# Attention and expert layers on one core: paired PSUM banks for VectorE, and inverse square roots, residual norm, half of the rotations and the expert bias on GpSimd

### What does this kernel compute?

```python
x = x + retention(_layernorm(x))          # layer 0; group norm inside
x = x + ffn(_layernorm(x))
x = x + scan(_layernorm(x))               # layer 1; H_proj = (H - mean) / (sqrt(var) + 1e-6)
x = x + ffn(_layernorm(x))

def ffn(x):
    h = x + attention(layer_norm(x, ln1_w, ln1_b), w_qkv, b_qkv, w_o, b_o)
    return h + moe_ff(layer_norm(h, ln2_w, ln2_b), w_gate, w1, b1, w2, b2)

def moe_ff(t):                            # per token
    tw, ti = top_k(softmax(t @ w_gate), 2);  tw = tw / sum(tw)
    for e in range(8):
        we = sum(where(ti == e, tw, 0))
        out += we[:, None] * (gelu(t @ w1[e] + b1[e]) @ w2[e] + b2[e])
```

### Which lines change?

Four things are changed together. VectorE's three single PSUM banks become two slots of two banks: a `max` cell now fills both halves of one slot and one VectorE reduce gives both maxima, and other pairs (`r_pair`, `s_psi`, `s_phi`) are joined likewise. The bank that the experts' second product had to itself is given up; its two halves go through ScalarE's ring and ScalarE copies them in two pieces. GpSimd takes over all inverse square roots (a power of -0.5 and one Newton round), the residual's norm, three of the six passes of each rotation and back-rotation in the second component, and the experts' output bias, which was a weighted sum by TensorE and VectorE and is now a row of 128 more columns beside each expert's weights. Finally `BURST`, the offset of the attention cells in a quarter of a run, goes from 0.28 to 0.16, and the expert weights get four slots in place of three. Cut to its core:

```diff
-WROW = 3 * NHID + HC
-W_SLOTS = 3
+WROW = 3 * NHID + HC + C
+W_SLOTS = 4
...
-BURST = 0.28
+BURST = 0.16
...
-        bank = [ctx.enter_context(nc.psum_tensor(f"bank{i}", [P, T], F32)) for i in range(8)]
-        X, O = bank[6], bank[7]
+        bank = [ctx.enter_context(nc.psum_tensor(f"bank{i}", [P, T], F32)) for i in range(4)]
+        two_banks = [ctx.enter_context(nc.psum_tensor(f"two{i}", [P, 2 * T], F32)) for i in range(2)]
+        X = bank[3]
         act_ring = Ring(bank[0:3])
-        dve_ring = Ring(bank[3:6])
+        dve_ring = Ring(two_banks)
...
-                for g in (2 * half, 2 * half + 1):
-                    rows = head_rows(g)
-                    pe.matmul(for_dve("max", n, t, qt, g)[:], Qs[rows, t % 2, P * qt:P * (qt + 1)],
-                              Km[rows, t % 2, :], start=True, stop=True).then_inc(dve_filled, 1)
+                dst = for_dve("max", n, t, qt, half)
+                for i in range(2):
+                    rows = head_rows(2 * half + i)
+                    last = pe.matmul(dst[:, T * i:T * (i + 1)], Qs[rows, t % 2, P * qt:P * (qt + 1)],
+                                     Km[rows, t % 2, :], start=True, stop=True)
+                last.then_inc(dve_filled, 1)
...
-            def g_weT(r):
-                pe.wait_ge(g_we, r + 1)
-                dst = for_dve("g_weT", r)
-                for tt in range(TT):
-                    last = pe.transpose(dst[0:NE, P * tt:P * (tt + 1)], we[:, r % 2, tt, :], ident[:])
-                last.then_inc(dve_filled, 1)
-
-            def g_bias(r):
-                pe.wait_ge(dve_freed, dve_ring.count("g_weT", r))
-                by_token(for_dve("g_bias", r), weT, b2[:]).then_inc(dve_filled, 1)
...
-                    if tile:
-                        pe.wait_ge(y_kept, tile)
-                at = P * h
+                dst = for_act("out", m, s, h)
                 for c in range(HC):
                     w2 = w_rows[:, tile % W_SLOTS, 2 * NHID + P * c:2 * NHID + P * (c + 1)].bitcast(F32)
-                    last = pe.matmul(O[:, at:at + P], hid[:, tile % 2, c, P * h:P * (h + 1)], w2,
+                    last = pe.matmul(dst[:, 0:P], hid[:, tile % 2, c, P * h:P * (h + 1)], w2,
                                      start=(c == 0), stop=(c == HC - 1))
-                if h == HALVES - 1:
-                    last.then_inc(m_out, 1)
+                last.then_inc(act_filled, 1)
...
             def output(m, s, h):
-                if h < HALVES - 1:
-                    return
                 tile = TILES * m + s
-                act.wait_ge(m_out, tile + 1)
-                if tile:
+                src = filled("out", m, s, h)[:, 0:C]
+                if h == 0 and tile:
                     act.wait_ge(y_out, 16 * tile)
-                act.copy(y_sb[:], O[:, 0:TILE]).then_inc(y_kept, 1)
+                act.copy(y_sb[:, C * h:C * (h + 1)], src).then_inc(act_freed, 1)
...
-            def newton_rsqrt(v, tmp1, y):
-                link(dve.tensor_scalar(y.bitcast(I32), v.bitcast(I32), 1, None, ALU.logical_shift_right))
-                link(dve.tensor_scalar(y.bitcast(I32), y.bitcast(I32), -1.0, RSQRT_MAGIC, ALU.mult, ALU.add))
-                for _ in range(3):
-                    link(dve.tensor_tensor(tmp1, y, y, ALU.mult))
-                    link(dve.scalar_tensor_tensor(tmp1, tmp1, 0.5, v, ALU.mult, ALU.mult))
-                    link(dve.scalar_tensor_tensor(y, tmp1, -1.5, y, ALU.add, ALU.mult))
...
             def r_newton(n):
-                v, t1, y = r_small[:, 0, 0:TT], r_small[:, 1, 0:TT], r_small[:, 2, 0:TT]
-                link(dve.tensor_scalar(v, r_mv[:, 0:TT, 1], EPS, None, ALU.add))
-                newton_rsqrt(v, t1, y)
+                dve.tensor_scalar(r_small[:, 0, 0:TT], r_mv[:, 0:TT, 1], EPS, None, ALU.add).then_inc(r_var, 1)
 
             def r_normal(n):
+                dve.wait_ge(r_root, 2 * n + 1)
                 normal(z_r, x[:, slot_of(n)], r_mv, r_small[:, 2, :]).then_inc(r_normed, 1)
...
             def s_rot(n, i):
                 if i == 0:
-                    dve.wait_ge(dve_freed, dve_ring.count("s_psi", n, 1))
+                    dve.wait_ge(dve_freed, dve_ring.count("s_psi", n))
                     dve.tensor_tensor(tmp[0], U[0], cos_t[:], ALU.mult)
                     link(dve.tensor_tensor(tmp[1], U[1], sin_t[:], ALU.mult))
                     link(dve.tensor_tensor(rot[0], tmp[0], tmp[1], ALU.add))
+
+            def s_scan(n, i):
+                if i == 1:
+                    dve.wait_ge(s_rot_in, scans(n) + 1)
+                scan = dve.tensor_tensor_scan(W[i], rate[:].broadcast_to([P, T]), rot[i], 0.0, ALU.mult, ALU.add)
+                if i == 0:
+                    link(scan)
                 else:
-                    dve.tensor_tensor(W[0], U[1], cos_t[:], ALU.mult)
-                    link(dve.tensor_tensor(W[1], U[0], sin_t[:], ALU.mult))
-                    link(dve.tensor_tensor(rot[1], W[0], W[1], ALU.subtract))
-
-            def s_scan(n, i):
-                link(dve.tensor_tensor_scan(W[i], rate[:].broadcast_to([P, T]), rot[i], 0.0, ALU.mult, ALU.add))
+                    scan.then_inc(s_summed, 1)
+                    dve.wait_ge(s_summed, scans(n) + 1)
...
             def f_normal(n, i):
                 y = f_small[:, 2, :]
                 if i == 0:
+                    dve.wait_ge(f_root, n + 1)
                     normal(zn_t, x[:, slot_of(n)], f_mv, y[:, TT:2 * TT]).then_inc(f_normed, 1)
-                else:
-                    normal(z[:, n % 2], x[:, slot_of(n)], f_mv, y).then_inc(z_done, 1)
...
             def row_max(n, t, qt, half):
-                for g in (2 * half, 2 * half + 1):
-                    col = HR * g + MAX_ROW
-                    dve.tensor_reduce(neg_max[:, t % 2, qt, col:col + 1], filled("max", n, t, qt, g)[:],
-                                      AX_X, ALU.max, negate=True).then_inc(dve_freed, 1)
+                cols = slice(2 * HR * half + MAX_ROW, 2 * HR * (half + 1), HR)
+                dve.tensor_reduce(neg_max[:, t % 2, qt, cols],
+                                  filled("max", n, t, qt, half)[:].rearrange("p (g k) -> p g k", g=2),
+                                  AX_X, ALU.max, negate=True).then_inc(dve_freed, 1)
...
-                for k, weight in enumerate((first, second)):
-                    last = dve.tensor_tensor(part[:, k], hot[:, k, mine, :],
-                                             weight.unsqueeze(2).broadcast_to([P, TT, NE]), ALU.mult)
-                link(last)
-                dve.tensor_tensor(we[:, r % 2], part[:, 0], part[:, 1], ALU.add).then_inc(g_we, 1)
-
-            def g_weT(r):
-                dve.tensor_copy(weT, filled("g_weT", r)[0:NE, :]).then_inc(dve_freed, 1)
-
-            def g_bias(r):
-                xf = x[:, slot_of(r)].rearrange("p t c -> p (t c)")
-                dve.wait_ge(a_xh, r + 1)
-                dve.tensor_tensor(xf, filled("g_bias", r)[:], xf, ALU.add).then_inc(dve_freed, 1)
...
         def pool_program(pool):
+            steps = [0]
+
+            def link(ins):
+                steps[0] += 1
+                ins.then_inc(pool_step, 1)
+                pool.wait_ge(pool_step, steps[0])
+
+            def rsqrt(small, width, done):
+                v, t1, y = (small[:, i, 0:width] for i in range(3))
+                link(pool.tensor_tensor(y, v, neg_half[:, 0:width], ALU.pow))
+                link(pool.tensor_tensor(t1, y, y, ALU.mult))
+                link(pool.tensor_tensor(t1, t1, v, ALU.mult))
+                link(pool.tensor_scalar(t1, t1, -0.5, 1.5, ALU.mult, ALU.add))
+                pool.tensor_tensor(y, y, t1, ALU.mult).then_inc(done, 1)
+
+            def r_newton(n):
+                pool.wait_ge(r_var, 2 * n + 1 - retentions(n))
+                rsqrt(r_small, TT, r_root)
+
+            def r_gn(n, i):
+                if i == 2:
+                    pool.wait_ge(dve_freed, dve_ring.count("r_gn", n, 2))
+                    rsqrt(r_small, NG, r_root)
+
+            def s_newton(n):
+                pool.wait_ge(r_var, 2 * n + 2 - retentions(n))
+                rsqrt(r_small, 2 * TT, r_root)
+
+            def f_newton(n):
+                pool.wait_ge(f_var, n + 1)
+                rsqrt(f_small, 2 * TT, f_root)
+
+            def g_newton(r):
+                pool.wait_ge(g_var, r + 1)
+                rsqrt(m_small, TT, g_root)
+
             def r_q(n):
                 pool.wait_ge(r_q_hi, retentions(n) + 1)
                 pool.tensor_tensor(qk_r_lo[:, 0, :], q_r, qk_r_hi[:, 0, :].bitcast(F32),
                                    ALU.subtract).then_inc(r_q_lo, 1)
 
+            def s_rot(n, i):
+                if i == 1:
+                    pool.wait_ge(dve_freed, dve_ring.count("s_psi", n))
+                    pool.tensor_tensor(rot_p[0], U[1], cos_t[:], ALU.mult)
+                    link(pool.tensor_tensor(rot_p[1], U[0], sin_t[:], ALU.mult))
```

(103 more changed lines are left out.)

80 lines of the change are left out of this document (34 added, 46 removed).

### Where does the old version spend its time?

One profiled execution on the slowest core, in us unless ns is written; L12 is line 12 of the kernel. 1 busy time (PEld: TensorE's weight loads), 2 busy tenths in 40 slices (PEclk: granted clock), 3 DMA queues, 4 the chain that ended last, 5 costly groups with the idle time before them and its releaser, 6 DMA issues.

```text
span 4415.6 us, 69125 instructions
## 1 busy us (share of the span) xinstructions
PE 3688.6 (84%) x25264; PEld 2274.9 (52%) x25264; DVE 2981.5 (68%) x8577; ACT 2531.6 (57%) x4739; POOL 1051.6 (24%) x1108
## 2 busy tenths in 40 slices
PE   4878898888888888888888988989898888888865
PEld 3444465545545455455554645555455445445544
DVE  5666666676777776767767676666766777877521
ACT  1434565665566565565655566555666666666642
POOL 0001113122141412213132221412214141322233
PEclk8777898999999898898988889888898999989987
DMA  4000122222222221222222222211222222222234
GB/s 154 1 1 9 56 71 70 66 72 67 66 79 76 76 74 60 77 73 71 80 65 73 65 74 69 83 61 59 73 65 81 70 75 76 69 78 76 89 96 149
DMA packets 212798, 314.28 MB, mean 71 GB/s; under 512 B 23912, under 2 KB 169456, under 8 KB 212336
## 3 DMA queue, kind: packets, MB, share of 16 engines
q0 software_dynamic: 50944, 222.84, 15.6%
q1 hardware_dynamic: 161520, 87.01, 6.8%
HBM read 249.21 MB, written 62.67 MB: 71 GB/s over the span
## 4 chain that ended last, share of the span: by engine, by line
PE 53%; DVE 26%; ACT 12%; issue 4%; POOL 3%; DMA 2%; POOLq 0%; DVEq 0%; ACTq 0%
PE bank L719 11%; DVE neg_max L1198 10%; PE bank L801 9%; PE bank L707 8%; ACT hid L913 4%; PE bank L688 3%; ACT probs L878 3%; POOL y_g L1394 2%; PE bank L541 2%; ACT L913 2%; PE bank L536 2%; PE bank L633 1%; PE bank L566 1%; PE bank L591 1%; PE bank L610 1%
## 5 line engine op out<-in xcount | busy, mean ns | idle before, releaser
L1198 DVE TENSOR_REDUCE neg_max<-bank 128x1 fp32r<-128x512 f32 x2048 | 1311.0, 683 | 514.5 <-PE bank L688 506.8
L878 ACT ACTIVATE probs<-bank 128x512 f32<-128x512 f32 x2048 | 1102.8, 599 | 505.1 <-PE bank L707 493.8
L688 PE MATMUL bank<-Km,Qs 32*128 32x512 f32 x2048 | 688.7, 532 | 160.2 <-DVE neg_max L1198 129.8
L707 PE MATMUL bank<-Qs,Km 32*128 32x512 f32 x2048 | 615.2, 521 | 126.5 <-ACT Qs L872 95.8
L719 PE MATMUL bank<-probs,val 128*32 128x512 f32 x4096 | 663.4, 725 | 1.2 <-ACT probs L878 1.2
L801 PEld LDWEIGHTS bank<-w_rows,hid 128*128 128x128 f32 x3840 | 542.7, 217 | 235.0 <-issue 195.9
L801 PE MATMUL bank<-w_rows,hid 128*128 128x128 f32 x3840 | 602.4, 307 | 5.1 <-ACT hid L913 2.9
L1377 POOL DMA_INDIRECT w_rows<-all_w,w_row_of x240 | 228.6, 952 | 944.0 <-PE bank L801 919.6
L707 PEld LDWEIGHTS bank<-Qs,Km 32*128 32x128 f32 x2048 | 232.8, 191 | 394.8 <-ACT probs L878 158.9
L913 ACT ACTIVATE hid<-bank,w_rows 128x256 f32<-128x256 f32 x960 | 375.6, 481 | 98.7 <-PE bank L789 95.0
L688 PEld LDWEIGHTS bank<-Km,Qs 32*128 32x128 f32 x2048 | 266.4, 194 | 249.1 <-DVE neg_max L1198 205.3
(11 more groups left out here) (270 smaller groups left out, 5671.0 us busy)
## 6 DMA issues: line engine op xcount, KB each, us to landing
xg<-xs SPq DMA_DIRECT2D x240, 128.0 KB, 5.0
ys<-y_sb SPq DMA_DIRECT2D x240, 128.0 KB
x<-in_x SPq DMA_DIRECT2D x16, 256.0 KB, 5.4
xs<-tn,row_of POOLq DMA_INDIRECT x256
y_g<-ys,row_of POOLq DMA_INDIRECT x256
out<-x SPq DMA_DIRECT2D x16, 256.0 KB, 2.4
xs<-x SPq DMA_DIRECT2D x4, 960.0 KB, 14.3
w_rows<-all_w,w_row_of POOLq DMA_INDIRECT x240, 5.2
```

What stands on the lines that cost most here:

```text
L688: pe.matmul(for_dve("max", n, t, qt, g)[:], Qs[rows, t % 2, P * qt:P * (qt + 1)], Km[rows, t % 2, :], start=True, stop=True).then_inc(dve_ ...
L707: pe.matmul(for_act("s", n, step, g)[:], Km[rows, t % 2, P * kt:P * (kt + 1)], Qs[rows, t % 2, :], start=True, stop=True).then_inc(act_fil ...
L878: act.activation(probs[:, step % 2, g, :], filled("s", n, step, g)[:], ACT.Exp, scale=SCALE).then_inc(act_freed, 1)
L1198: dve.tensor_reduce(neg_max[:, t % 2, qt, col:col + 1], filled("max", n, t, qt, g)[:], AX_X, ALU.max, negate=True).then_inc(dve_freed, 1)
```

### How fast was the old version?

| | before |
|---|---|
| time, median of 3 runs | 4410.97 us (4401.46 to 4416.07) |
| the profiled execution's own time, and its span | 4417.48 us, 4415.6 us |
| busy: TensorE matmul, VectorE, ScalarE, GpSimd | 3688.6, 2981.5, 2531.6, 1051.6 us |
| granted TensorE clock, mean | 0.886 of full speed |
| chain of waits that ended last | TensorE 53%, VectorE 26%, ScalarE 12%, issue 4%, GpSimd 3%, DMA 2% |

### What was expected?

The prediction took VectorE, in order and late at the ring, to hold TensorE back. Waits and bias work gave about 205 us off, less 25 of costs, net about 180: 4230 us, 8 times in 10 between 4110 and 4390.

### What happened to the run time?

Faster: a run takes 4.2% less time than it did.

| | before | after |
|---|---|---|
| time, median | 4409.91 us (4 runs, 4401.46 to 4416.07) | 4224.89 us (4 runs, 4223.98 to 4230.06) |
| ratio to before, 95% interval | | 0.9584 (0.9566 to 0.9602) |
| span of the profiled execution | 4415.6 us | 4228.2 us |
| TensorE busy; the rest of the span | 3688.6; 727.0 us | 3532.6; 695.6 us |
| granted TensorE clock of that execution, mean | 0.886 of full speed | 0.896 of full speed |

The changed kernel is 185 us faster. The granted clock was higher too; what that may be worth is estimated further down.

The account below looks back on a forecast made before the run.

Parts of the forecast that it names:

- TensorE is held back by VectorE, and half of its waits on the row maxima and the smaller ones go, about 120 us.: TensorE's waits on VectorE, apart from that for the expert weights: half expected to go, about 120 us.
- The wait for the expert weights (51 us) and some 35 us of TensorE's own transposes and products go.: Output bias of the experts: TensorE's whole 51 us wait, with some 35 us of its own work, was to vanish.
- VectorE loses 560 to 600 us of work.: VectorE's work over the run: 560 to 600 of 2981 us to leave, a fifth, most of it not on the path.
- 120 to 165: VectorE's reduces: one in place of two saves at most 0.16 us fixed cost, over 1024 pairs 120 to 165 us.
- The rotations' 65 us: Second component's rotations: half, six passes of 0.68 us in 16 runs, leave VectorE, 65 us.
- 280 us of VectorE's inverse square roots leave.: Norms' roots on VectorE: eleven instructions, 2.2 us each root, 128 of them, about 280 us to leave.
- About 25 us of cost by GpSimd's queue, ScalarE's copies and the shared ring.: Costs: VectorE waiting for GpSimd at every norm, 240 more ScalarE copies, experts' output sharing ScalarE's ring; 25 us.
- The way to slower: GpSimd late with norms' roots, VectorE stalls, TensorE starves; 256 us eats the gain, about 4460 us; slower given 0.17.

### Why the time was right and most of its reasons were not

The main cause of the 185 us is the pairing of VectorE's PSUM banks, and it acts on TensorE. Taken out of the changed kernel it costs 121.5 us; put alone into the kernel before it saves 121.6 us (4412.85 to 4291.23). The intervals of these two kernels' times are 15 and 20 us either way, so that the two figures agree to 0.1 us is chance. The products for the row maxima use 32 of the 128 rows each, so two can run side by side if both may write. With slots of two banks they do: the 2048 products keep TensorE busy 540 us in place of 689, though one lasts about as long as before (521 and 532 ns).

How the 121 us come about is shown in part. The score products for ScalarE spread out meanwhile (696 us busy against 615), so what the side-by-side pairs save is read from both score products counted together, a moment once: 827 us before, 776 with the pairing alone; 857 in the changed kernel without the pairing, 780 with it. That is 51 to 77 us. With the pairing alone TensorE's idle time also fell, by 33 us; in the changed kernel it did not. The rest was not told apart, and a part of it goes with the granted clock, see below. The pairing as tried includes the joined pairs of the mixers and the experts' output through ScalarE's ring, which were not tried apart.

The parts, each by the run without it:

| part | effect on the time, us |
|---|---|
| paired banks | -121.5 |
| expert bias in the gathered weight rows, added by GpSimd | -92.2 |
| inverse square roots on GpSimd | -34.9 |
| half of the rotations on GpSimd | +37.9 |
| offset 0.16 in place of 0.28 | +52.4 |
| sum | -158.3 |
| measured, all together | -185.0 |

The 27 us that the sum leaves open may lie with the residual's norm, the fourth weight slot, or parts acting together; none of these was tried. The costs of the rotations and of the offset are not independent: the expert layer's norm on VectorE, 93.8 us in the changed kernel, took 45.7 with the rotations put back and 35.6 with the offset put back.

The granted clock of TensorE, for which the prediction has no term and which the table does not set apart, went along. Its mean, as a share of full speed, was 0.883 to 0.890 in the runs of the kernel before and 0.896 to 0.902 in the changed kernel; 0.886 to 0.890 with the pairing taken out, and 0.891 to 0.903 with the pairing alone. Within one kernel the time goes with it: with the pairing alone 4312 us at 0.891 and 4256 at 0.903. An estimate, from the slope within each kernel over 44 runs: 32 us for 0.01 of the clock (6 to 61 by the kernel), so some 37 of the 185 us, and about 30 of what each of the pairing and the bias is worth. It does not stand in for the pairing: in one run each, the kernel before took 4398.93 us at 0.890 and that with the pairing alone 4312.14 at 0.891, 87 us less. Whether a change itself raises the granted clock, no run shows.

Point by point:

- *TensorE is held back by VectorE, and half of its waits on the row maxima and the smaller ones go, about 120 us.* This step failed. TensorE's idle time fell from 727 to 696 us, 31 us in all, and its waits on VectorE from 446 to 415, the wait for the expert weights included; the fall of its busy time, 156 us, was not foreseen apart from the bias. Old waits did shrink (the max product's wait for VectorE from 130 to 87 us), but a new one came, the transpose of the expert layer's normed rows, 133 us against 10. That the forecast for these waits equals what the pairing gave by another way is luck.
- *The wait for the expert weights (51 us) and some 35 us of TensorE's own transposes and products go.* The total, 86 us, is close to the 92.2 us that the bias cost when it was put back; the split was off. The kernel before spent 26.3 us on those transposes and 38.9 us on those products, 65 in all, and with the bias put back TensorE's busy time rose by 82 us, its idle time not at all: the wait itself came back at 20 us, and other waits shrank.
- *VectorE loses 560 to 600 us of work.* It lost 343 (2981.5 to 2638.7). The reduces gave 66 (1311.0 to 1244.6) and not 120 to 165: single reduces already overlapped, two in 1.28 us, against 1.22 for one of two maxima. The rotations' 65 us were eaten: the three forward passes left on VectorE grew from 0.68 or 0.69 to 1.01, 1.56 and 1.47 us while GpSimd rotated beside them, 32 us in 16 runs, and the norm of the expert layer grew from 35.4 to 93.8 us, of which 48 went with the rotations put back (45.7). With the rotations back VectorE was busy 22 us less.
- *280 us of VectorE's inverse square roots leave.* They left, as 217 us of busy time (VectorE is busy 2855.7 us with them put back; the 280 counted the gaps after each instruction too), and were worth 34.9 us: VectorE had idle time for them, 745 us of it in the changed kernel waiting for max products. In return VectorE waits for GpSimd's roots 107 us in the changed kernel (31.0, 28.9, 28.3, 13.8 and 5.2 us by the group that waits).
- *About 25 us of cost by GpSimd's queue, ScalarE's copies and the shared ring.* Far too small, and the two costs that counted were not named: the offset (+52.4 us) and the two engines slowing each other in the rotations (+37.9 us).
- *The way to slower: GpSimd comes late, VectorE stalls 2 us at each of 128 norms, 256 us in all.* The 107 us of waits make 0.84 us a norm, and taking them away, with the roots back on VectorE, made the kernel slower by 34.9 us and not faster.

So the time came out right, 4224.89 against 4230 us, by luck, because errors met: the prediction had 86 us for the bias, 120 for waits and 25 of costs, 181 in all; measured were 92 for the bias, 121 for the pairing by another way, 35 for the roots, some 27 not assigned, and 90 of costs.

Why the offset of 0.16 costs 52 us is shown only in part: with 0.28 TensorE's busy time is 36 us less and its idle time 19 us less, both score products together 18 us of it (762 us against 780). The granted clock was higher too, 0.902 to 0.908, but in one run each at 0.902 the kernel with 0.28 took 4178.86 us and the changed kernel 4223.98. What in the order does this was not tried apart.

The new wait for the expert layer's normed rows comes with the pairs and grows with the offset of 0.16; the trip to GpSimd for the root is not its cause. It is 10 us in the kernel before (single banks, 0.28), 15 with single banks and 0.16, 71 with the pairing alone and 47 in the changed kernel with 0.28, and 133 in the changed kernel (pairs, 0.16). With the roots back on VectorE it stayed at 138.6, with the rotations back it was 86.1. Why the pairs bring it stays open.

### What carries over to other kernels?

Where products use a part of the array's rows, look at busy time against count times mean: a ratio of 0.63 for pairs that could reach 0.5 is TensorE time to be had, and the ring that hands out one bank at a time can be what holds the second product back. Then count all lines that can share the array together: here one line fell by 149 us and the two score products together by 47. Work moved from one engine to another is worth what the path gives for it, not its sum: 217 us of roots taken from VectorE were worth 35 us, and a bias with 65 us of TensorE's own work 92. Before a fall of TensorE's busy time is put down to a change, compare the granted clock of the runs. Take a bundle of changes apart by undoing each: here two of five parts cost time, and each of the two kernels without one of them was faster than the whole.

### What did the runs show of the hardware?

VectorE and GpSimd slowed each other where both ran passes over two operands in SBUF. A stretch of the changed kernel's timeline (start us, us):

```profile
1952.30 1.76 POOL L1337 TENSOR_TENSOR arena<-arena,sin_t 128x512 f32<-128x512 f32 x1
...
1952.84 1.77 DVE L1070 TENSOR_TENSOR arena<-arena,sin_t 128x512 f32<-128x512 f32 x1
...
1954.13 1.60 POOL L1338 TENSOR_TENSOR arena<-arena 128x512 f32<-128x512 f32 x1
...
1954.64 1.64 DVE L1071 TENSOR_TENSOR arena<-arena 128x512 f32<-128x512 f32 x1
```

VectorE's pass of 0.68 us took 1.77 beside GpSimd's, and GpSimd's took 1.60 to 1.76 against 1.26 in the back-rotations, which ran beside no VectorE pass over two tensors. The Trainium skill, SBUF — State Buffer, "Who interferes with whom", says that a VectorE instruction with two SBUF inputs contends with a GpSimd instruction that reads SBUF; the trace agrees, with those numbers. The reduces, which read PSUM, stayed at 1222 to 1223 ns in every run with pairs. The expert layer's norm, which reads one tensor and two columns, was slowed as well, from 339 ns in the mean before to 793, at most 1420: of its 128 passes 93 took over 450 ns, 64 of them beside a back-rotation pass of GpSimd, which kept its 1.26 us, and 29 beside GpSimd's bias addition.

GpSimd's power on 4 or 8 columns took 1.05 to 1.67 us, while its other operations of that size took 0.20:

```profile
L1301 POOL TENSOR_TENSOR f_small<-f_small,neg_half 128x8 f32<-128x8 f32 x32 | 53.5, 1671 | 72.3 <-DVE f_small L1139 72.3
...
L1303 POOL TENSOR_TENSOR f_small<-f_small 128x8 f32<-128x8 f32 x32 | 6.5, 202 | 2.5
```
